# A four-layer graph network on one core: set-up in parts, own step lists for the first and last turns, other banks at the end

### What does this kernel compute?

```python
def norm(x): return jnp.maximum((x - mean(x)) / jnp.sqrt(var(x) + 1e-5), 0.0)

def L0(x, adj, W1, b1, gamma, beta, W2, b2):          # two hypergraph convolutions
    H = (adj != 0); w = adj[:, 0, :]                  # per graph
    conv = lambda x, W, b: Dn * (H @ (Be * (H.T @ (x @ W.T)))) + b
    h = layer_norm(relu(conv(x, W1, b1)), gamma, beta)
    return conv(h, W2, b2) + x

def L1(X, A, Wv, bv, aw, ab, Wk, bk):                 # attention as a transition, 3 hops
    Xw = X @ Wv + bv
    e = leaky_relu((Xw @ aw[:256, 0])[:, None, :] + (Xw @ aw[256:, 0])[:, :, None] + ab[0], 0.2)
    T = normalized_rows(A * exp(e))
    return relu(X @ Wk[0] + bk[0] + T @ X @ Wk[1] + bk[1] + T @ T @ X @ Wk[2] + bk[2])

def L2(X, A, Wp, bp, C):                              # 8 heads of 32
    Xp = X @ Wp + bp; Xc = Xp @ C.T                   # per head
    return relu(concat_heads(tanh(A * (Xc @ Xp.T)) @ Xp))

def L3(x, a, kernel):
    return relu((a @ x) @ kernel) * (rows of x that are not all zero)

for L in (L0, L1, L2, L3):
    x = x + L(norm(x), adj, ...)
```

### Which lines change?

The set-up is cut into five parts. W1 is loaded ahead of the small parameters and split ahead of `f_m` (ACT the high part, DVE the low part). The columns, the row products on TensorE, W2 with gamma, and the other weights come later: TensorE's `set_up` stands behind the fourth `f_conv1` of graph 0, W2 is scaled and split between ACT and DVE ahead of `f_z` and `f_zT`, the low parts of the other weights are made by GpSimd, and the rest by DVE ahead of `f_xw`. Turns 0 to 4 and everything from turn 15 on have written step lists of their own for each engine, the loop runs turns 5 to 14, and the order inside the loop's turn is changed. For the last graph (`ends`) the head of the k_ steps, and for the last but one (`apart`) their tail, use `ring_f` banks in place of `ring_b`.

```diff
+def run_steps(graphs, steps):
+    for k, step, *which in steps:
+        step(Graph(k % graphs, 0), *which)
...
+        def apart(g):
+            return isinstance(g.turn, int) and g.index() == G - 2
+        def ends(g):
+            return isinstance(g.turn, int) and g.index() == G - 1
+        def hT_bank(g, c):
+            return ring_f[c][:] if ends(g) else ring_b[0][:, c]
+        def xp_bank(g, t):
+            return ring_f[2 - 2 * t][:] if ends(g) else ring_b[1][:, t]
+        def xn_bank(g, s):
+            return ring_f[1 + s][:] if ends(g) else ring_b[1][:, s]
+        def ax_bank(g, c):
+            return ring_f[c][:] if apart(g) else ring_b[0][:, c]
+        def out_bank(g, s):
+            return ring_f[2 - 2 * s][:] if apart(g) else ring_b[1][:, s]
...
-        def all_turns(engine, turn):
-            for b in (0, 1, 2, 3, 4):
+        def all_turns(engine, first, turn, last):
+            run_steps(G, first)
+            with engine.Fori(5, G - 1) as b:
                 turn(b)
-            with engine.Fori(5, G) as b:
-                turn(b)
-            for b in (G, G + 1, G + 2, G + 3):
-                turn(b)
+            run_steps(G, last)
...
+            sp.dma_start(v3(stage[:, 0:1024], 2), t2(W1T)).then_inc(w1_loaded, 16)
+            sp.dma_start(b1_bc[:], row(b1, DH)).then_inc(w1_loaded, 16)
+            sp.dma_start(b2_bc[:], row(b2, D)).then_inc(w1_loaded, 16)
...
+            def set_up_weights():                        # GpSimd, ahead of the rstd of H1 of graph 0
+                for k in range(1, len(weights)):
+                    w, src = weights[k]
+                    pool.wait_ge(set_act, HT_ + k + 1)
+                    pool.tensor_tensor(w[:, 1], src, w[:, 0].bitcast(F32), ALU.subtract).then_inc(set_pool, 1)
...
+            def set_up_w1():                             # ACT, ahead of f_m
+                act.wait_ge(w1_loaded, 16 * W1_LOADS)
+                act.activation(w1[:, 0], weights[0][1], ACT.Copy).then_inc(set_act, 1)
+            def set_up_w2():                             # ACT, ahead of f_z
+                act.wait_ge(par_loaded, 16 * PARAM_LOADS)
+                for k in range(HT_):
+                    act.activation(w2[:, 0, k], w2_src[:, k], ACT.Copy, scale=gam_c[:, k:k + 1]).then_inc(set_act, 1)
...
             def set_up_w2():                             # DVE, ahead of f_zT
...
                 dve.wait_ge(set_pe, 1)
                 bias_row(0, ring_b[0][0:64, 0, 0:D], xc_s[0:64, 1, 0:D])
                 for k in range(HT_):
-                    v = stage[:, 1024 + k * D:1024 + (k + 1) * D]
-                    step(dve.tensor_scalar(v, v, gam_c[:, k:k + 1], None, ALU.mult), now=(k == HT_ - 1))
-                split(w2[:, 0], w2[:, 1], stage[:, 1024:2048].rearrange("p (t n) -> p t n", t=4))
+                    dve.wait_ge(set_act, k + 2)
+                    step(dve.scalar_tensor_tensor(w2[:, 1, k], w2_src[:, k], gam_c[:, k:k + 1],
+                                                  w2[:, 0, k].bitcast(F32), ALU.mult, ALU.subtract))
...
             def f_conv1(g, s):
                 if s == 0 and not seen(g, 1):
-                    set_up()
+                    pe.wait_ge(set_dve, SET_W1)
...
+                if s == 3 and not seen(g, 1):
+                    set_up()
...
             def f_xw(g, s):
                 if s == 0:
+                    if not seen(g, 1):
+                        pe.wait_ge(set_dve, SET_W2)
...
             def k_hT(g):
-                if seen(g, 1):
-                    pe.wait_ge(gated.sem, gated.after(g, 2 * UNITS - 1, ago=1))
+                if ends(g):
+                    pe.wait_ge(x2_out.sem, x2_out.after(g, 2))
+                else:
+                    if seen(g, 1):
+                        pe.wait_ge(gated.sem, gated.after(g, 2 * UNITS - 1, ago=1))
...
             def k_scores(g, u):
                 part, t = divmod(u, NT)
                 if u == 0:
...
-                    if seen(g, 1):
-                        pe.wait_ge(ax_lo.sem, ax_lo.after(g, 2, ago=1))
-                    if seen(g, 1):
-                        pe.wait_ge(o_made.sem, o_made.after(g, 2, ago=1))
+                    if ends(g):
+                        if seen(g, 1):
+                            pe.wait_ge(ot_out.sem, ot_out.after(g, 2, ago=1))
+                    else:
+                        if seen(g, 1):
+                            pe.wait_ge(ax_lo.sem, ax_lo.after(g, 2, ago=1))
+                        if seen(g, 1):
+                            pe.wait_ge(o_made.sem, o_made.after(g, 2, ago=1))
...
             def turn(b):                                 # TensorE, the loop
                 run_turn(b, G, (
-                    (0, f_m, 0), (2, k_attend, 2), (0, f_m, 1), (2, k_scores, 4), (0, f_u, 0), (0, f_u, 1),
+                    (0, f_m, 0), (0, f_m, 1), (2, k_attend, 2), (2, k_scores, 4), (0, f_u, 0), (0, f_u, 1),
...
-                    (0, f_zT, 0), (0, f_zT, 1), (0, f_zT, 2), (0, f_zT, 3), (0, f_xw, 0), (0, f_xw, 1),
-                    (2, k_attend, 6), (0, f_xw, 2), (0, f_xw, 3), (2, k_outT, 0), (2, k_attend, 7), (0, f_m2, 0),
-                    (0, f_m2, 1), (1, k_hT), (2, k_outT, 1), (0, f_y, 0), (0, f_y, 1), (1, k_xp, 0), (1, k_xp, 1),
+                    (0, f_zT, 0), (0, f_zT, 1), (1, k_hT), (0, f_zT, 2), (0, f_zT, 3), (0, f_xw, 0), (0, f_xw, 1),
+                    (0, f_xw, 2), (0, f_xw, 3), (2, k_attend, 6), (0, f_m2, 0), (0, f_m2, 1), (2, k_outT, 0),
+                    (2, k_attend, 7), (0, f_y, 0), (2, k_outT, 1), (0, f_y, 1), (1, k_xp, 0), (1, k_xp, 1),
...
-                    (0, f_q, 0), (0, f_q, 1), (0, f_q, 2), (2, k_ax, 0, 0), (0, f_q, 3), (2, k_ax, 0, 1),
-                    (2, k_ax, 1, 0), (2, k_ax, 1, 1), (2, k_out, 0), (0, f_tt, 0), (0, f_tt, 1), (2, k_out, 1),
-                    (0, f_tt, 2), (0, f_tt, 3), (0, f_r1), (1, k_scores, 0), (0, f_r, 0), (1, k_scores, 1),
+                    (0, f_q, 0), (0, f_q, 1), (2, k_ax, 0, 0), (0, f_q, 2), (0, f_q, 3), (2, k_ax, 0, 1),
+                    (2, k_ax, 1, 0), (2, k_ax, 1, 1), (2, k_out, 0), (2, k_out, 1), (0, f_tt, 0), (0, f_tt, 1),
+                    (0, f_tt, 2), (1, k_scores, 0), (0, f_tt, 3), (0, f_r1), (1, k_scores, 1), (0, f_r, 0),
...
+            last = (                                     # TensorE; -1 is the last graph
...
+                (-1, f_r, 1), (-2, k_scores, 3), (-1, f_x1), (-2, k_scores, 4), (-2, k_attend, 2),
+                (-2, k_attend, 3), (-1, f_x2, 0), (-2, k_scores, 5), (-1, f_x2, 1), (-2, k_attend, 4),
+                (-2, k_scores, 6), (-2, k_attend, 5), (-2, k_scores, 7), (-2, k_attend, 6), (-1, k_hT),
+                (-2, k_outT, 0), (-2, k_attend, 7), (-2, k_outT, 1), (-1, k_xp, 0), (-1, k_xp, 1), (-1, k_xc, 0),
+                (-1, k_xc, 1), (-1, k_xn, 0), (-1, k_xn, 1), (-1, k_scores, 0), (-2, k_ax, 0, 0),
+                (-1, k_scores, 1), (-1, k_attend, 0), (-1, k_scores, 2), (-2, k_ax, 0, 1), (-1, k_attend, 1),
+                (-1, k_scores, 3), (-1, k_attend, 2), (-2, k_ax, 1, 0), (-1, k_scores, 4), (-1, k_attend, 3),
+                (-1, k_scores, 5), (-2, k_ax, 1, 1), (-1, k_attend, 4), (-1, k_scores, 6), (-2, k_out, 0),
+                (-1, k_attend, 5), (-1, k_scores, 7), (-2, k_out, 1), (-1, k_attend, 6), (-1, k_attend, 7),
...
```

More of the change, by code:

```diff
@@ L367, in _ @@
                 sp.dma_start(xh_t[0:64, 1, 0:256], bk[2:3, :].broadcast_to([64, D])).then_inc(par_loaded, 16)
+            for dst, src in (
+                (v3(stage[:, 2048:2560], 2), t2(Wk[0])),
+                (v3(stage[:, 2560:3072], 2), t2(Wk[1])),
+                (v3(stage[:, 3072:3584], 2), t2(Wk[2])),
+                (v3(stage[:, 3584:4096], 2), t2(Wp)),
+                (v3(stage2[:, 0:512], 2), t2(K3)),
+            ):
+                sp.dma_start(dst, src).then_inc(more_loaded, 16)
+            sp.dma_start(ct[:], CT.rearrange("t p n -> p t n")).then_inc(more_loaded, 16)
             load_at(first)
@@ L416, in turn @@
                 run_turn(b, G, (
-                    (1, next_adjt), (2, next_at), (0, next_wrow), (3, next_at2), (4, store), (0, next_x),
-                    (0, next_adj),
-                ))
-            all_turns(sp, turn)
+                    (0, next_x), (2, next_at), (0, next_wrow), (4, store), (2, next_at2), (0, next_adj),
+                    (0, next_adjt),
+                ))
+            first = (
+                (0, next_wrow), (0, next_adjt), (0, next_adj), (0, next_at), (1, next_wrow), (0, next_x),
+                (1, next_x), (1, next_adjt), (1, next_adj), (2, next_wrow), (2, next_x), (2, next_adj),
+                (2, next_adjt), (3, next_x), (1, next_at), (3, next_adj), (3, next_adjt), (3, next_wrow),
+                (0, store), (0, next_at2), (1, next_at2), (2, next_at), (4, next_x), (4, next_adjt),
+                (4, next_wrow), (2, next_at2), (4, next_adj),
+            )
+            last = (
```

(113 more changed lines are left out.)

395 lines of the change are left out of this document (329 added, 66 removed).

### What does the profiler show before the change?

One profiled execution on the slowest core, in us unless ns is written; L12 is line 12 of the kernel. 1 busy time (PEld: TensorE's weight loads), 2 busy tenths in 40 slices (PEclk: granted clock), 3 DMA queues, 4 the chain that ended last, 5 costly groups with the idle time before them and its releaser, 6 DMA issues.

```text
span 1712.0 us, 26942 instructions
## 1 busy us (share of the span) xinstructions
PE 1512.7 (88%) x9850; PEld 1099.2 (64%) x9850; DVE 1158.8 (68%) x2528; ACT 907.6 (53%) x1511; POOL 295.5 (17%) x343
## 2 busy tenths in 40 slices
PE   3678799999899999989999998999999899999875
PEld 2576567677676666767666676766667676667432
DVE  5565676867676686767678676767868676775633
ACT  2233556464555646465655646556564645655543
POOL 2011111302121130212113030211303021121000
PEclk9888899999999999999999999999999999999988
DMA  7010111021211202121210212121030212101110
GB/s 213 1 50 19 50 38 56 1 81 50 81 50 54 76 0 80 49 80 49 80 49 0 83 46 80 49 80 49 0 104 25 80 49 80 49 14 47 36 63 13
DMA packets 58543, 92.07 MB, mean 54 GB/s; under 512 B 4288, under 2 KB 23296, under 8 KB 58496
## 3 DMA queue, kind: packets, MB, share of 16 engines
q1 hardware_dynamic: 58496, 91.44, 16.0%
HBM read 83.04 MB, written 8.39 MB: 53 GB/s over the span
## 4 chain that ended last, share of the span: by engine, by line
PE 56%; issue 21%; DVE 12%; ACT 6%; POOL 2%; DMA 1%; SPq 0%; ACTq 0%; POOLq 0%; DVEq 0%
PE ring_f L1013 35%; PE ring_b L1272 7%; PE ring_b L1013 7%; PE pv_acc L1288 4%; DVE bns L760 3%; DVE att L959 2%; PE ring_f L1181 2%; POOL rstd L434 2%; ACT hf L482 1%; DVE rows L860 1%; DMA x_in<-in_x 1%; DVE rows L910 1%; DVE xc_s L784 1%; ACT xp_n L472 1%; PE ring_f L1149 1%
## 5 line engine op out<-in xcount | busy, mean ns | idle before, releaser
L959 DVE TENSOR_TENSOR att<-ring_b,at 128x1024 f32<-128x1024 f32 x256 | 306.0, 1219 | 104.2 <-PE ring_b L1272 103.7
L611 ACT ACTIVATE att<-att 128x1024 f32<-128x1024 f32 x256 | 262.6, 1053 | 145.3 <-DVE att L959 143.4
L434 POOL TENSOR_TENSOR rstd<-var,mhalf 128x4 f32<-128x4 f32 x80 | 81.0, 1012 | 865.1 <-DVE var L775 865.1
L1013 PE MATMUL ring_f<-w,uz 128*128 128x256 f32 (+1 forms) x896 | 192.3, 337 | 5.1 <-DVE w L676 4.6
L1013 PE MATMUL ring_f<-m,tr_h 128*128 128x256 f32 x1024 | 190.7, 287 | 0.0
L1272 PE MATMUL ring_b<-xc_t,xp_t 32*128 32x512 f32 x1024 | 158.3, 690 | 33.3 <-DVE att L959 32.2
L1013 PEld LDWEIGHTS ring_f<-m,tr_h 128*128 128x128 f32 x1024 | 158.8, 191 | 34.1 <-issue 34.1
L1013 PEld LDWEIGHTS ring_f<-w,uz 128*128 128x128 f32 x896 | 153.0, 193 | 43.0 <-issue 11.7
L1288 PE MATMUL pv_acc<-att,xp_n 128*32 128x512 f32 x1024 | 140.2, 620 | 19.1 <-ACT att L611 19.1
L1013 PEld LDWEIGHTS ring_f<-m,inc_n 128*128 128x128 f32 x1024 | 127.7, 194 | 44.1 <-issue 30.6
L1013 PE MATMUL ring_f<-m,inc_n 128*128 128x256 f32 x1024 | 135.3, 289 | 20.3 <-POOL m L438 18.9
(11 more groups left out here) (147 smaller groups left out, 2762.7 us busy)
## 6 DMA issues: line engine op xcount, KB each, us to landing
at<-in_adjT SPq DMA_DIRECT2D x32, 1024.0 KB, 6.7
rows<-in_adjT SPq DMA_DIRECT2D x16, 1024.0 KB, 5.3
adj_n<-in_adj SPq DMA_DIRECT2D x16, 1024.0 KB, 5.3
x_in<-in_x SPq DMA_DIRECT2D x16, 512.0 KB, 9.6
out_x<-h SPq DMA_DIRECT2D x16, 512.0 KB, 9.3
wrow<-in_adj SPq DMA_DIRECT2D x16, 256.0 KB, 6.6
att<-in_Wk SPq DMA_DIRECT2D x3, 256.0 KB, 7.3
att<-in_W2T SPq DMA_DIRECT2D x1, 512.0 KB, 4.6
```

The lines of the kernel that those rows point to most:

```text
L434: pool.tensor_tensor(rstd[k][:], var[k][:], mhalf[:], ALU.pow).then_inc(rstd_made[k].sem, 1)
L611: act.activation(v, v, ACT.Tanh).then_inc(tanh_made.sem, 1)
L959: dve.tensor_tensor(att[:, u % 2, 2 * half:2 * half + 2], ring_b[half][:], at[:, u % NT].unsqueeze(1).broadcast_to([P, 2, N]), ALU.mult).t ...
L1013: ins = pe.matmul(dst, lhsT, rhs, start=(first and n == 0), stop=(last and n == len(pairs) - 1), skip_group_check=True)
```

### How fast was the old version?

| | |
|---|---|
| time, median of 3 (lowest to highest) | 1710.2 us (1709.0 to 1710.37) |
| the profiled execution's own time, its span | 1713.86 us, 1712.0 us |
| busy in the span: TensorE (PE), VectorE (DVE), ScalarE (ACT), GpSimd (POOL) | 88%, 68%, 53%, 17% |
| mean granted TensorE clock | 0.96 |
| the chain that ended last: PE, issue, DVE, ACT | 56%, 21%, 12%, 6% |

### What happened to the run time?

The kernel now needs 3.5% less time.

The changed kernel takes 1650.05 us (1648.46 to 1650.71) against 1709.6 us, a ratio of 0.9652 with a 95% interval of 0.9637 to 0.9667. The forecast was 1682 us with a range of 1664 to 1696: the sign was right, and the gain, 59.6 us, is about twice the 28 us of the sum.

A forecast was written before the change was run, and what follows sets the result against it. The prediction took TensorE as the limit in the middle (busy 93.11 of 100 us) and chains through several engines at head and tail. It summed 1710 - 10 (head) - 14 (tail) - 4 (loop and fill) = 1682 us, range 1664 to 1696.

The forecast's parts named there:

- the 28 us of the sum: Whole kernel: gains of about 10 us in head, 14 us in tail, 4 us in loop and fill.
- the loop's term: Loop and fill: the new step order gives 0.4 us a turn, 4 us over ten turns and the fill.
- The head: Set-up before the first convolution: its 13.3 us wait goes, about 3 us come back, net about 10 us.
- the 3 us: Head: estimated loss from set-up work now in VectorE's queue between the norm and the second weight product.
- The tail: Last graph: own banks take 12.7 us off the path, transposes start some 3 us earlier, 2 us taken back; net about 14.
- The displaced products: Tail: products moved between the last graph's units fill waits but lengthen some; 2 us taken back.
- the earlier start: Tail: with banks of their own the last graph's transposes can start some 3 us earlier.
- The fill: First turns, counted together with the loop: 4 us gained over ten turns and the fill.

### Why was the prediction right in its sign and wrong in its size?

The kernel went from 1709.4 us to 1693.1 with the new set-up alone, to 1657.6 with the new order of the loop's turn used in all turns, back up to 1666.3 with the written lists of the first turns, and to 1650.1 with the written lists of the last turns and their banks. **The main cause of the gain is the order inside the turn: 35.5 us.** It shortens a turn, the time from one graph's last `xa` (the tile with which its f_ steps end) to the next graph's, from 98.1 or 99.0 us to 96.1 us in some 14 turns.

*The step that failed was the loop's term.* The prediction gave the new order 0.4 us a turn, because the longest wait (the output product behind the adjacency product, 1.4 us) keeps its neighbours, and 4 us in all. That wait did stay at 1.4 us. But the order took 2 to 3 us a turn from other places: from the sum of the shorter waits, which was not added up, and from a clock that the prediction named (0.98) and did not price. The rows of single turns (length, busy PE, PEld, DVE, ACT, POOL, granted clock, DMA share, GB/s) show where; two of the kernel before:

```profile
714.36:812.53 98.17, 91.07 (x616) 66.54 (x615) 71.21 (x157) 56.01 (x94) 18.47 (x21) 1.00 0.17 56
812.53:911.49 98.96, 92.48 (x616) 67.64 (x615) 71.35 (x156) 56.24 (x94) 18.47 (x21) 0.98 0.16 56
```

and one of the changed kernel:

```profile
889.80:985.90 96.10, 90.84 (x616) 66.56 (x615) 70.93 (x155) 56.01 (x94) 17.35 (x21) 1.00 0.17 57
```

- Waits, about 2 us a turn. At full clock a turn fell from 98.17 to 96.10 us, and 1.84 of these 2.07 us are TensorE's idle time, 98.17 - 91.07 = 7.10 us before and 96.10 - 90.84 = 5.26 us after. Several short waits went (1.4 us ahead of the scores, 0.6 us in the z transposes, 0.5 us at f_q), and only part came back as other waits. Nearly half of it is one step: with the next graph's transposes put back behind f_m2, on TensorE and in ScalarE's list, the turn took 97.0 to 97.1 us and the kernel 1659.2 us. The other half belongs to the rest of the order; which moves of which engine bring it was not tested.
- Clock, about 0.9 us in the turns where it fell. In the two rows of the kernel before, the turn at 0.98 has 1.41 us more of busy TensorE for the same 616 matmuls and 0.62 us less of idle time. In the profiled execution nine of ten turns of the kernel before had a mean granted clock of 0.98, and with the new set-up alone six of ten, with 99.0 us at 0.98 and 98.1 us at 1.00 in the same run. With the new order every turn of the loop was at 1.00. The row of the kernel before for the stretch of the last scores and the z transposes, and the row of the same stretch in the changed kernel:

```profile
836.00:841.00 5.00, 4.77 (x26) 3.04 (x21) 2.96 (x4) 3.70 (x8) 0.00 (x0) 0.66 0.00 0
```

```profile
912.80:917.20 4.40, 4.20 (x37) 2.95 (x33) 3.03 (x6) 3.13 (x6) 0.00 (x0) 1.00 0.00 0
```

A mean of 0.66 means that TensorE ran at 1.2 GHz for most of the stretch and at 2.4 GHz for the rest; the granted clock was 0.50 from 837 to 839 and 1.00 from 840 on. Just ahead TensorE had waited 0.47, 0.79 and 1.38 us between short products. But these waits do not explain the fall by themselves: the turn before it, which kept 1.00, has the same three (0.47, 0.79 and 1.37 us). The last of them in that turn, and in the turn where the clock fell, with the scores behind it:

```profile
737.53 1.14 PE L1272 MATMUL ring_b<-xc_t,xp_t 32*128 32x512 f32 x8 [1.37 <-DVE att L959]
```

```profile
835.70 1.69 PE L1272 MATMUL ring_b<-xc_t,xp_t 32*128 32x512 f32 x8 [1.38 <-DVE att L959]
```

What lets the clock fall in one turn and not in its neighbour stays open, and what keeps it up in the new order was not tested. The idle time of a turn alone does not tell, since the changed kernel with the transposes moved back on TensorE alone, which has 7.5 us of idle time in a turn, stayed at 1.00.

*The head was right in kind and too small.* Predicted were 13.3 us for the first convolution's wait less 3 us for the work moved behind it; measured were 16.3 us with the set-up alone (interval 12.8 to 23 us). In the trace the first convolution starts 15.0 us earlier and is 1.8 us shorter, because it runs at a granted clock of 1.00 instead of 0.74, a gain that the prediction did not have. So the second weight product came 16.8 us earlier, and the rest of the set-up on VectorE took 3.2 of them back one product later, where TensorE waited 4.75 us: the 3 us were well estimated. Part of the surplus is not the set-up: in the profiled executions four of that run's ten turns kept the full clock and one of the kernel before, which makes some 2.7 us.

*The tail was right in size, with wrong parts.* Predicted were 14 us, from banks of their own that let the last graph start early; the last lists together with the banks measured 16.2 us, against the same kernel without them (1666.3 us). In the two traces the last graph's transposes follow the last `xa` after 7.4 us instead of 16.0, 8.7 us where 3 had been foreseen, since the lists also put the scores and products of the graph ahead earlier. From these transposes to the last graph's first scores 14.5 us went, 11.7 instead of 26.1 (12.7 had been foreseen). Against that, the last graph's own f_ steps became 5.6 us slower with that other work among them (101.6 us for 96.0). The displaced products, for which 2 us had been taken back, cost nothing: from the first to the last scores of the last graph it is 26.8 us, 27.2 without the lists. The banks of the last graph's head, which the prediction gave the earlier start, were worth 2.9 us by the medians (1653.0 us without them) and 1.9 us by the drains of the two traces. The rest belongs to the lists and to the other graph's adjacency product and output in banks of their own; these two were not taken apart.

*A cost was not foreseen.* The fill was counted together with the loop, as a gain; the written lists of the first turns lost 8.7 us against the plain order: 12.8 us went between graphs 1 and 4, of which some 4 us came back in the drain. In that stretch TensorE waited 4.8 us more ahead of the scores and 3.9 us more for `att`, the tile of gated scores, ahead of the `pv_acc` products. It was also busy for 275.1 us instead of 272.2, since the granted clock was 0.97 and 0.98 in the first two of the three turns where it was 1.00 with the plain order.

### What carries over to other kernels?

In this pipeline the many small waits of a turn were worth more than the longest one, which the change left as it was. For another one, add up all of them, look for a step that is ready and could stand in each, and multiply by the turns. When a step is moved on one engine, move its consumers in the other engines' lists too; here one step put back in TensorE's list alone cost 26.5 us, and put back in ScalarE's list too only 9.1 us. Time written-out lists for the first turns against the plain loop order; here they were 8.7 us worse.

### What did the runs show of the hardware?

TensorE's granted clock can differ from turn to turn in one execution of one loop: 1.00 and 0.98 in neighbouring turns of identical work, 98.28 and 98.94 us. A mean clock of 0.98 in a stretch of 100 us hid 5 us at 0.66, and was worth 0.9 us a turn. With the new set-up alone the executions of one kernel line up by their mean granted clock, from 1690.5 us at 0.973 to 1697.7 us at 0.964. The fall came behind waits of at most 1.38 us, and the same waits stood in a turn where the clock did not fall.
